# Expert shares of a mixture-of-experts layer: plain scatters to two tables and a summing tail, in place of ordered accumulating scatters

**Trace summary.** How to read it: one execution, slowest core, us unless ns; L and a number is a source line. 1 busy time by engine, 2 the same in 40 slices (tenths; PEclk the granted TensorE clock), 3 DMA queues, 4 the chain that set the end, 5 groups by cost and what they waited for, 6 DMA issues and landing times. The chain is left out here.

```text
span 2516.9 us, 41229 instructions
## 1 busy us (share of the span) xinstructions
PE 2204.5 (88%) x13914; PEld 1471.2 (58%) x13914; DVE 1630.1 (65%) x3956; ACT 1430.2 (57%) x2481; POOL 1586.6 (63%) x1545
## 2 busy tenths in 40 slices
PE   3676999999999999999999479999999999968771
PEld 2345666666666666666665246666665666646551
DVE  5886555555555555555554568888888888857660
ACT  2222454444444544444444568988988988947551
POOL 5662655655566556555666348887887888826565
PEclk8778999999999999999999779999999999989985
DMA  2002000000000000000000100000000000025553
GB/s 85 1 1 99 1 1 1 1 1 1 1 1 1 1 1 1 1 1 1 1 2 1 51 6 12 17 17 14 15 17 13 17 17 6 7 59 125 100 93 57
DMA packets 63435, 53.68 MB, mean 21 GB/s; under 512 B 9520, under 2 KB 51952, under 8 KB 62960
## 3 DMA queue, kind: packets, MB, share of 16 engines
q1 hardware_dynamic: 47920, 40.61, 5.4%
q0 software_dynamic: 15296, 10.30, 3.0%
HBM read 32.07 MB, written 20.92 MB: 21 GB/s over the span
## 5 line engine op out<-in xcount | busy, mean ns | idle before, releaser
L860 ACT ACTIVATE probT<-score_t 128x512 f32<-128x512 f32 (+3 forms) x768 | 335.1, 488 | 585.1 <-PE score_t L747 580.8
L1013 POOL TENSOR_TENSOR prob_sum<-prob_sum,probT 128x1024 f32<-128x1024 f32 (+3 forms) x256 | 414.5, 1619 | 50.3 <-ACT probT L860 27.3
L909 DVE TENSOR_REDUCE neg_part<-work 128x2 f32<-128x1024 f32 (+3 forms) x256 | 250.5, 1021 | 196.2 <-PE work L727 195.2
L759 PE MATMUL av<-probT,v_sb 128*64 128x512 f32 (+3 forms) x1536 | 286.9, 494 | 0.0
L1005 POOL TENSOR_SCALAR_AFFINE_SELECT probT<-probT 128x256 f32<-128x256 f32 x256 | 119.3, 466 | 265.1 <-ACT probT L860 264.5
L1020 POOL TENSOR_TENSOR prob_sum<-probT 128x768 f32<-128x768 f32 x64 | 135.0, 2109 | 174.9 <-ACT probT L860 174.9
L1583 PE MATMUL l_bank<-l_h,l_w 128*128 128x512 f32 x512 | 230.4, 593 | 1.0 <-ACT l_x L1687 1.0
L1941 POOL DMA_INDIRECT sums<-e_y_rows,e_to_row x92 | 146.6, 1594 | 125.6 <-DMA sums<-e_y_rows,e_to_row 60.7
L1715 DVE TENSOR_SCALAR l_xhat<-l_bank,l_mv,l_rstd 128x128 f32<-128x128 f32 x512 | 173.0, 400 | 49.8 <-POOL l_rstd L1475 42.6
L909 DVE TENSOR_REDUCE neg_max<-work 128x2 f32<-128x256 f32 (+3 forms) x128 | 103.3, 826 | 137.1 <-PE work L727 137.1
L1632 ACT ACTIVATE l_h<-l_bank,l_col 128x512 f32<-128x512 f32 x256 | 175.5, 687 | 26.2 <-PE l_bank L1550 24.9
(11 more groups left out here) (289 smaller groups left out, 5856.6 us busy)
## 6 DMA issues: line engine op xcount, KB each, us to landing
e_w_raw<-in_e_w SPq DMA_DIRECT2D x46, 256.0 KB, 3.8
sorted_rows<-sink SPq DMA_DIRECT2D x1, 6026.0 KB, 18.3
e_rows<-sorted_rows SPq DMA_DIRECT2D x23, 262.0 KB, 3.1
l_w<-in_l_w SPq DMA_DIRECT2D x16, 256.0 KB, 2.9
resid<-in_x SPq DMA_DIRECT2D x4, 512.0 KB, 7.2
sums<-resid SPq DMA_DIRECT2D x8, 256.0 KB, 3.9
out<-sums SPq DMA_DIRECT2D x8, 256.0 KB, 4.2
w_raw<-in_wqkv SPq DMA_DIRECT2D x1, 1536.0 KB, 8.1
```

The lines of the kernel that those rows point to most:

```text
L759: ins = pe.matmul(av[half(h), c0:CH], v_sb[:, t // 2 % 2, j, t % 2 * P + h * DH:t % 2 * P + h * DH + DH], probT[:, n % RING, h, c0:CH], st ...
L860: act.activation(probT[:, n % RING, h, c0:CH], st[:, (2 * n + h) % 3, c0:CH], ACT.Exp, scale=SCALE)\
L909: slots.release(dve.tensor_reduce(to.rearrange("p h a -> p (h a)"), work[:, slots.at("rows", n, r), :, 0:width], AX.X, ALU.max, negate=Tru ...
L1013: pool.tensor_tensor(to, to, slot, ALU.add).then_inc(summed.sem, 1)
```

**Old kernel.**

| what | value |
|---|---|
| time, median of 3 runs | 2519.15 us (2518.51 to 2524.29) |
| time of the profiled execution | 2519.02 us |
| its span | 2516.9 us |
| TensorE, VectorE, ScalarE, GpSimd busy over the span | 88%, 65%, 57%, 63% |
| first and last accumulating scatter begin | 2270.61 us, 2503.77 us |
| the copy to `out` is issued from | 2506.93 us |
| TensorE, VectorE, ScalarE, GpSimd busy from 2300 to 2340 us | 32.72, 29.20, 27.48, 23.79 us of 40 |
| VectorE in the units' five 128x512 lines (2068, 2066, 2085, 2090, 2073) | 63.8 + 41.3 + 15.8 + 15.7 + 15.7 us over 23 units |

**Task.**

```python
xn = _layernorm(x)                                   # x: (4, 1024, 128), float32
x = x + attention(xn) + fp4_feed_forward(xn)
xn = _layernorm(x)
x = x + eight_linear_attention_layers(xn) + experts(xn)

def experts(flat_x):                                 # 4096 rows of 128; 8 experts, hidden width 512
    logits = flat_x @ router_w + router_b
    topk_scores, topk_idx = top_k(logits, 2)
    gates = softmax(topk_scores)
    mixed = 0
    for e in range(8):
        h = gelu(flat_x @ w1[e] + b1[e], approximate=False)
        y = h @ w2[e] + b2[e]
        w_e = sum(where(topk_idx == e, gates, 0.0), axis=-1, keepdims=True)
        mixed = mixed + w_e * y
    return mixed
```

**Patch.** A row now carries two numbers, one for each of its experts' shares (the row for the first, the row plus 4096 for the second). The scatters of the units write these shares plainly to a table `parts` of 8192 rows and a sink region of its own for each unit; no two scatters write one row, so GpSimd no longer waits for landings. The scaled rows have two buffers in place of three. The base is no longer stored ahead of the units. After them, the two halves of `parts` are loaded into two spent buffers, added to each other and to the base, and the sums are stored to `out` from SBUF. The first three row loads are issued at the end of the linear layers' stage. Within a slot, TensorE, ScalarE and VectorE take the up products, GELUs and halves of a unit in two parts, with work of the next unit between. The diff, cut to its core:

```diff
-ROW = D + 3
-GATE0, ID, X0, GATE1 = 0, 1, 2, ROW - 1
+ROW = D + 4
+GATE0, FIRST, X0, SECOND, GATE1 = 0, 1, 2, ROW - 2, ROW - 1
...
+    def load_rows(self, sp, sorted_rows, u):
+
+        r = u % self.RING
+        sp.dma_start(flat(self.rows[r]), sorted_rows[u * CH:(u + 1) * CH, :].rearrange("(p t) c -> p (t c)", t=TC))\
+          .then_inc(self.rows_in[r].sem, 16)
+
+    def wait_rows(self, eng, u):
+        eng.wait_ge(self.rows_in[u % self.RING].sem, 16 * (u // self.RING + 1))
...
-    part = slice(i, i + ROW - 1)
+    part = slice(X0 * i, X0 * i + X0 + D)
...
         yT = sbuf(ctx, nc, "e_y_t", [P, 2, CH])
-        ys = sbuf(ctx, nc, "e_y_rows", [P, 3, TC, D])
...
+        def load_parts(eng, i):
+
+            if i == 1:
+                eng.wait_ge(x_turned.sem, N + CHUNKS)
+            for r in range(2):
+                eng.wait_ge(landed[r].sem, 16 * TC * ((N + 1 - r) // 2))
+            size = BATCH * SEQ // HALVES
+            for q in range(HALVES):
+                at = i * BATCH * SEQ + q * size
+                eng.dma_start(part[i][:, q * size:(q + 1) * size].rearrange("p (t d) -> p t d", d=D),
+                              k.parts[at:at + size, :].rearrange("(t p) d -> p t d", p=P))\
+                   .then_inc(part_in[q].sem, 16)
...
-            for u in range(2):
-                load_rows(u)
-            sp.dma_start(k.sums[BATCH * SEQ:, :].rearrange("(t p) d -> p t d", p=P), k.sink[:, :, X0:X0 + D])\
-              .then_inc(stored.sem, 16)
-            for c in range(CHUNKS):
-                sp.wait_ge(based.sem, c + 1)
-                sp.dma_start(k.sums[c * CH:(c + 1) * CH, :].rearrange("(t p) d -> p t d", p=P),
-                             k.resid[:, c * TC:(c + 1) * TC, :]).then_inc(stored.sem, 16)
-            load_rows(2)
             for u in range(3, N):
                 weights.load(sp, u, free(u))
-                load_rows(u)
-            pieces = 8
-            each = BATCH * SEQ // pieces
-            sp.wait_ge(added.sem, 16 * TC * N)
-            for i in range(pieces):
-                sp.dma_start(out[i * each:(i + 1) * each, :], k.sums[i * each:(i + 1) * each, :])\
-                  .then_inc(stored.sem, 16)
-            sp.wait_ge(stored.sem, 16 * (CHUNKS + 1 + pieces))
+                sp.wait_ge(x_turned.sem, u - 2)
+                sp.wait_ge(noted.sem, 3 * (u - 2))
+                weights.load_rows(sp, k.sorted_rows, u)
+            load_parts(sp, 0)
+            for c in range(CHUNKS):
+                sp.wait_ge(based.sem, CHUNKS + 2 * (c + 1))
+                sp.dma_start(out[c * CH:(c + 1) * CH, :].rearrange("(t p) d -> p t d", p=P),
+                             k.resid[:, c * TC:(c + 1) * TC, :]).then_inc(stored.sem, 16)
+            sp.wait_ge(stored.sem, 16 * CHUNKS)
...
-            pool.wait_ge(stored.sem, 16 * (CHUNKS + 1))
             for u in range(N):
                 pool.wait_ge(scaled.sem, u + 1)
-                pool.wait_ge(noted.sem, 2 * (u + 1))
-                hold(pool, added, 16 * TC * u)
+                pool.wait_ge(noted.sem, 3 * (u + 1))
                 for t in range(TC):
-                    pool.indirect_dma_start(k.sums[:, :],
+                    pool.indirect_dma_start(k.parts[:, :],
                                             bass.IndirectOffsetOnAxis(ap=to_row[:, u, t:t + 1], axis=0),
-                                            ys[:, u % 3, t, :], None, compute_op=ALU.add).then_inc(added.sem, 16)
+                                            ys[:, u % 2, t, :], None).then_inc(landed[u % 2].sem, 16)
...
             def turn_in(u):
-                pe.wait_ge(xs_in[u % 3].sem, 16 * (u // 3 + 1))
+                weights.wait_rows(pe, u)
...
-            def up(u):
+            def up(u, parts):
                 r = u % 2
                 pe.wait_ge(w_low.sem, w1_by(u))
                 pe.wait_ge(x_hi.sem, u + 1)
                 pe.wait_ge(x_lo.sem, u + 1)
-                for f in range(FC):
+                for f in parts:
...
+            for s in SLOTS:
+                if here(s + 1):
+                    up(s + 1, (0, 1))
+                if here(s + 2):
+                    turn_in(s + 2)
+                if here(s + 1):
+                    up(s + 1, (2, 3))
+                if here(s - 1):
+                    turn_out(s - 1)
+                if here(s):
+                    down(s)
+            pe.wait_ge(hg.sem, N * FC)
             for c in range(CHUNKS):
                 hold(pe, based, c - len(BASE) + 1)
                 for t in range(TC):
                     at = c * CH + t * P
-                    ins = pe.transpose(bank[BASE[c % 3]][:, t * P:(t + 1) * P], k.state[:, at:at + P], k.ident[:])
-                ins.then_inc(base_turned.sem, 1)
-                if c == 4:
-                    turn_in(0)
-            pe.wait_ge(based.sem, CHUNKS)
-            for s in SLOTS:
-                if here(s + 1):
-                    up(s + 1)
-                if here(s - 1):
-                    turn_out(s - 1)
-                if here(s + 2) and s + 2:
-                    turn_in(s + 2)
-                if here(s):
-                    down(s)
+                    ins = pe.transpose(bank[BASE[c % 5]][:, t * P:(t + 1) * P], k.state[:, at:at + P], k.ident[:])
+                ins.then_inc(x_turned.sem, 1)
...
             def scale_rows(u):
                 act.wait_ge(y_turned.sem, u + 1)
-                act.wait_ge(noted.sem, 2 * (u + 1))
-                hold(act, added, 16 * TC * (u - 2))
+                act.wait_ge(noted.sem, 3 * (u + 1))
+                hold(act, landed[u % 2], 16 * TC * (u // 2))
                 for t in range(TC):
-                    ins = act.activation(ys[:, u % 3, t, :], bank[OUT][:, t * P:(t + 1) * P], ACT.Identity,
+                    ins = act.activation(ys[:, u % 2, t, :], bank[OUT][:, t * P:(t + 1) * P], ACT.Identity,
                                          scale=gate[:, u, t:t + 1])
                 ins.then_inc(scaled.sem, 1)
...
             for s in SLOTS:
+                if here(s + 2):
+                    split_w1(s + 2)
                 if here(s + 1):
-                    gelus(s + 1)
+                    gelus(s + 1, (0, 1))
+                if here(s + 2):
+                    high_half(s + 2)
+                if here(s + 1):
+                    gelus(s + 1, (2, 3))
                 if here(s - 1):
                     scale_rows(s - 1)
-                if here(s + 2):
-                    split_w1(s + 2)
-                    high_half(s + 2)
                 if here(s + 1):
                     split_w2(s + 1)
                 if here(s):
                     bias(s)
+            load_parts(act, 1)
...
             def note(u):
                 r = u % 3
-                dve.wait_ge(xs_in[r].sem, 16 * (u // 3 + 1))
+                weights.wait_rows(dve, u)
                 dve.tensor_tensor(gate[:, u, :], xs[r][:, :, GATE0], xs[r][:, :, GATE1], ALU.add)\
                    .then_inc(noted.sem, 1)
-                dve.tensor_copy(to_row[:, u, :], xs[r][:, :, ID]).then_inc(noted.sem, 1)
+                dve.tensor_tensor(lower[:, u % 2, :], xs[r][:, :, FIRST], xs[r][:, :, SECOND], ALU.min)\
+                   .then_inc(noted.sem, 1)
+                dve.wait_ge(noted.sem, 3 * u + 2)
+                dve.tensor_tensor(to_row[:, u, :], lower[:, u % 2, :], k.sink_row[:, u, :], ALU.min)\
+                   .then_inc(noted.sem, 1)
...
-            for c in range(CHUNKS):
-                dve.wait_ge(base_turned.sem, c + 1)
-                r = flat(k.resid[:, c * TC:(c + 1) * TC, :])
-                dve.tensor_tensor(r, r, bank[BASE[c % 3]][:], ALU.add).then_inc(based.sem, 1)
+            dve.wait_ge(k.made.sem, CONSTANTS + 6)
             for s in SLOTS:
-                if here(s + 1):
-                    halves(s + 1)
                 if here(s + 2):
                     split_w1(s + 2)
+                if here(s + 1):
+                    halves(s + 1, (0, 1))
+                if here(s + 2):
                     low_half(s + 2)
+                if here(s + 1):
+                    halves(s + 1, (2, 3))
+                if here(s + 2):
                     note(s + 2)
                 if here(s + 1):
                     split_w2(s + 1)
+            for c in range(CHUNKS):
+                dve.wait_ge(x_turned.sem, N + c + 1)
+                r = flat(k.resid[:, c * TC:(c + 1) * TC, :])
+                dve.tensor_tensor(r, r, bank[BASE[c % 5]][:], ALU.add).then_inc(based.sem, 1)
+            for c in range(CHUNKS):
+                r = flat(k.resid[:, c * TC:(c + 1) * TC, :])
+                both = slice(c * CH, (c + 1) * CH)
+                dve.wait_ge(part_in[c // (CHUNKS // HALVES)].sem, 32)
+                dve.tensor_tensor(part[0][:, both], part[0][:, both], part[1][:, both], ALU.add)\
+                   .then_inc(based.sem, 1)
+                dve.wait_ge(based.sem, CHUNKS + 2 * c + 1)
```

(78 more changed lines are left out.)

**Estimate beforehand.** GpSimd's accumulating scatters were taken as the bound. First GELU 2242.5 us plus 22 x 7.4, last unit, scatters and landing gave 2422; loads, adds and store a span of 2456, time 2460 us, range 2446 to 2476.

**Outcome.** The edit hardly moved the run time (-0.33%).

The changed kernel took 2512.17 us (median of nine runs, 2508.65 to 2516.48), against 2519.15 us before, also nine runs: ratio 0.9967, 95% interval 0.9958 to 0.9976. That is 7 us off where 59 us were forecast. The profiled execution has a span of 2507.0 us, against 2516.9 us.

The account below looks back on a forecast made before the run.

Parts of the forecast that it names:

- What bounds the kernel before: Experts stage: GpSimd's queue sets the pace, four accumulating scatters a unit at 1.594 us, next unit after landing; about 9.7 us a unit.
- Plain scatters are cheap: GpSimd in the experts stage: a plain scatter holds it for 1.141 us, so a unit's four stay under 6 us.
- the compute sets the pace: Experts stage: without the wait between units, and with the new slot order removing some waits, 7.4 us a unit.
- The last unit's way to its scatters: After the last unit's first GELU: about 10 us for its second layer, turn and scaling.
- the scatters and their landing: End of the last unit: 5.5 us for its scatters and 2 us of landing, reaching 2422 us.
- The start: Start of the experts stage: base sums leave, rows are loaded ahead, first GELU at 2242.5 us; 6 us won.
- The tail: After the last landing, hidden by nothing: 24 us for 4 MB of loads, 5.5 us of adds, 3.9 us last store.
- The way to slower: Scatters into two tables land no faster, GpSimd keeps 9.7 us a unit, tail added: some 2539 us; chance of slower 0.02.

**Why the prediction was wrong.**

**Main cause.** The forecast was 2460 us and the kernel took 2512.17 us. The gain of the scatters was there and was lost again to a wait for the loads, above all TensorE's wait for the rows of a unit. The new slot order takes a unit's columns and rows at the start of a slot, while SyncE may issue the column load only when the bias of the unit three back, the last ScalarE step of the slot before, is done; the row load stands behind it in the queue. A unit took 10.57 us, against 10.47 us before. With a fourth column buffer and nothing else changed the same kernel took 2430.3 us at 6.53 us a unit, 0.9656 of the kernel before, where the change by itself was at 0.9967. Of the 4.0 us between the two paces, 2.8 us were TensorE's wait for the rows and 1.2 us its longer work, at a granted clock of 0.88 against 1.00.

**What bounds the kernel before: right.** The prediction put the pace down to GpSimd's accumulating scatters, each waiting for the landings of the unit before. With plain scatters and the old slot order the kernel took 2457.4 us and 7.67 us a unit; the first units before, whose ScalarE did not yet have to wait for a scatter, ran at 7.7 us. The pace that it gave, about 9.7 us later on, holds for the last seven steps alone (9.6 us); from the first unit to the twentieth it was 10.47 us.

**Plain scatters are cheap: right, and more so.** Forecast was 1.141 us of GpSimd each, from the sorting scatter; measured 0.992 us.

**The step that failed: "the compute sets the pace", at 7.4 us.** The prediction counted the engines' work and the scatters and had no term for a unit's loads, which were in time before. It read the reordering as waits taken out, and said nothing of when the load of each tile may be issued under the new order. In the kernel before, TensorE's turn of the rows began 4.2 us and ScalarE's weight split 5.0 us after the start of the bias (2303.24, 2307.45 and 2308.28 us), and the transfer cost TensorE 0.37 us. In the changed kernel both stand close behind the bias; over 19 units TensorE waited 54.2 us for the rows and ScalarE 34.9 us for the columns. From the first GELU of the first unit to that of the last, 222.4 us went by (2237.84 to 2460.22 us) where 22 x 7.4 = 162.8 us were forecast, 59.6 us more. The last unit's way to its scatters added 4.5 us; an earlier start (4.7 us), the scatters and their landing (1.4 us) and a cheaper tail (7.2 us) took back 13.3 us, which leaves 51 us of the span, 2507.0 us against 2456. As a second, opposite error, the work itself was put too long: without that wait the new order runs at 6.53 us, not 7.4, and VectorE's work, put at about 7 us a unit, was 6.36 us there (120.84 us over 19 units).

**The start: right.** From the first weight split to the table load of the first GELU 5.7 us were won (10.0 to 4.3 us), where about 6 us were forecast. That this GELU came 4.7 us before its forecast time is luck: the split itself began 5.1 us earlier than in the kernel before.

**The tail: right in kind, too dear in size.** From the last landing to the end the sum had 24 us of loads, 5.5 us of adds and 3.9 us of store, 33.4 us; the trace shows 26.2 us (2480.8 to 2507.0), as the first adds began 12.7 us after the loads were issued and the rest overlapped. This gave back 7.2 us and hid part of the miss.

**The way to slower: not what happened.** It was that scatters keep GpSimd at its old pace of 9.7 us a unit, for 2539 us. A pace like the old one did return, though not on GpSimd: with the wait between units put back into the changed kernel the pace was 10.70 us, so the order between units was not what held it.

**Left open.** 5.1 us of the spans' difference arise ahead of the experts' stage, in stages whose work the change hardly touches. In the traces of four variants of the changed kernel that stage's first weight split began at 2233.91 to 2235.96 us, 2.7 to 4.7 us earlier than in the one trace of the kernel before. The kernel before alone spread over 2512.36 to 2519.92 us in the 13 runs beside the experiments. What of the 5.1 us belongs to the change wasn't tried. Nor was a row load issued ahead of the column load in SyncE's queue, or a split that doesn't wait for the columns, with three buffers kept: the fourth buffer took both waits away at once.

**What to carry to other kernels.**

When a change moves a tile's use to the start of a step, follow its load back to the wait in front of it, and also to the waits of every load ahead of it in the same queue: here a tile of five numbers a partition held up 264 KB of rows whose buffer was free. A long wait of the issuing queue is no proof by itself: with the old slot order SyncE stood at the same wait for 98.8 us, and a unit still took 7.67 us. What counts is a wait that recurs in each unit on the engine that sets the pace. Here, with the DMA engines busy for 0.36 of those units, one more buffer of the tile that is released last removed it. The Trainium skill, page "Trainium Kernel Development and Optimization", section "Best Practices", says that "consistent bubbles can mean SBUF/PSUM ran out"; the trace agrees so far, with 19 waits of TensorE of about 2.9 us, one a unit, and one wait left after a fourth column buffer. What had run out was the buffers of one tile; a fourth one fitted into SBUF.

**What the runs showed of the hardware.**

- A plain scatter of 128 rows of 512 B held GpSimd for 0.992 us, the accumulating one for 1.594 us. The plain scatters also made fewer packets: the software queue's total fell from 15296 to 4992 at the same 10.30 MB. Kernel before, then changed kernel, DMA queues of the page (packets, MB, share of 16 engines):

```profile
q0 software_dynamic: 15296, 10.30, 3.0%
```

```profile
q0 software_dynamic: 4992, 10.30, 1.2%
```

- The Trainium skill, page "DMA: Bandwidth & Descriptors", section "Rules for kernel authors", says that an accumulating DMA must wait for the semaphore of an earlier one that touches the same bytes. No run here shows a lost addition. What such a wait costs is seen with plain scatters: put between the units of the kernel with four column buffers, it took the time from 2430.3 to 2459.9 us.
- TensorE lost speed to the waits too: where it stood idle for about 2.9 us a unit its granted clock was 0.88 of full speed over 19 units (0.74 from 2280 to 2300 us), a mix of the two levels, 1.2 and 2.4 GHz. A turn of four tiles took 1.12 us in one unit (2422.89 us) and 0.66 us in the unit before it (2413.34 us). With four column buffers the clock was 1.00, with TensorE busy for 123.46 of 124.10 us.
